# Layer 1's values as packed stationary tiles, with their halves added by VectorE

## What was changed

Layer 1's values lie as packed tiles: for each head one stationary tile of 128 keys whose 128 columns are the 64 high and the 64 low columns. The high and the low probabilities are multiplied with that tile, and the rest of the keys, high and low probabilities stacked on partitions, with one more tile. A head's product then has two halves of 64 rows; ScalarE copies one half of each head to SBUF (OB), VectorE adds the other (OS), ScalarE rounds the sum (OH) and GpSimd makes its low part (OL, VectorE before). ScalarE's copies of the remaining probabilities (RH) are halved. In the preparation, Wq and Wo arrive and are split in pieces by VectorE, where GpSimd made the low part of Wo; values are scattered by GpSimd alone, and the low rows come by DMA; the first tiles of layer 1 are loaded into its ring and their first products are made in the preparation. Layer 0's preparation loads the tiles of block 1 early and has some jobs in another order. The last tiles' normalization is made in part by ScalarE and VectorE. The offsets differ.

```diff
 UNIT[1]
-        dict(S=-3.6, M=-2.6, E=-2.1, NR=-1.3, NP=-2.5, PT=-0.2))
+        dict(S=-3.5, M=-2.8, E=-2.4, NR=-1.6, NP=-2, PT=-0.1))
 DUO[1]
-       dict(PR=2.5, RH=3.1, RL=4.3, PV=(4.6, 5.2), OH=(5.4, 5.8), OL=(6.3, 6.3)))
+       dict(PR=2.7, RH=3.2, RL=3.9, PV=(3.9, 5.3), OB=(5, 5.3), OS=(5.3, 6.2), OH=(5.8, 6.6), OL=(6, 6.5)))
 QUAD[1]
-        dict(WO=2.9, each=0.1, RD=6.2))
+        dict(WO=3.2, each=0.1, RD=4.8))
...
+def packed_values(l, b, first, low):
+    columns = slice(HD, 3 * HD) if low else slice(0, 6 * HD)
+    return l["v"][:, b, first:first + KC, columns].rearrange("p u (e x) -> p u e x", e=2)[:, :, :, 0:HD]
...
 PV, TensorE
+                    for e in range(2):
+                        out = bank[:, BLOCK * e:BLOCK * e + BLOCK]
+                        nc.tensor.matmul(out, v[:, P * e:P * e + P], high[:, e, :], start=True, stop=False)
+                        nc.tensor.matmul(out, v[:, P * e:P * e + P], low[:, e, :], start=False, stop=False)
+                        last = nc.tensor.matmul(out, v[:, 2 * P + P * e:3 * P + P * e], rest[:, n % RESTS, j, :], start=False, stop=True)
+                    last.then_inc(s["pv_done"], 1)
+                    continue
                 for e in range(2):
                     vh, vl = (v[:, first + HD * e:first + HD * e + P] for first in (0, V_LOW))
                     product(nc, bank, (vh, vl), (high[:, e, :], low[:, e, :]), start=(e == 0), stop=False)
-                last_high, last_low = (x[:, n % RESTS, j, :] for x in rest) if quads else (high[:, 2, :], low[:, 2, :])
...
 RH, ScalarE
-                    for again in range(2):
-                        last = nc.scalar.activation(rest[0][HD * again:HD * again + HD, n % RESTS, o, :],
-                                                    bank_of["PR", n, 0][HD * o:HD * o + HD, 0:BLOCK], ACT.Copy)
+                    rows = slice(HD * o, HD * o + HD)
+                    last = nc.scalar.activation(rest[rows, n % RESTS, o, :], bank_of["PR", n, 0][rows, 0:BLOCK], ACT.Copy)
 OB, ScalarE
+                for e in range(2):
+                    rows, others = (slice(HD * x, HD * x + HD) for x in (e, 1 - e))
+                    last = nc.scalar.activation(gathered[rows, k % 2, :], bank_of["PV", n, j][others, BLOCK * e:BLOCK * e + BLOCK], ACT.Copy)
+                last.then_inc(s["O_crossed"], 1)
 OS, VectorE
+                for e in range(2):
+                    rows = slice(HD * e, HD * e + HD)
+                    x = gathered[rows, k % 2, :]
+                    last = nc.vector.tensor_tensor(x, bank_of["PV", n, j][rows, BLOCK * e:BLOCK * e + BLOCK], x, ALU.add)
+                last.then_inc(s["O_summed"], 1)
 OL, GpSimd
+                nc.gpsimd.tensor_tensor(low, gathered[:, it.nth % 2, :], high.bitcast(F32), ALU.subtract).then_inc(s["O_split"], 1)
...
 preparation of layer 1
-        pool.wait_ge(split, 3)
-        nc.gpsimd.tensor_tensor(l1["wo"][1][:], sto, l1["wo"][0][:].bitcast(F32), ALU.subtract)
+        def wo_low(i):
+            dve.wait_ge(split, 2 * PIECES + i + 1)
+            high, low = (w[:, 2 * i:2 * i + 2, :] for w in l1["wo"])
+            nc.vector.tensor_tensor(low, piece_of(i), high.bitcast(F32), ALU.subtract).then_inc(split, 1)
+        for j in range(TILES):
+            sp.dma_start(l1["ring"][:, j, :], x_tile(j)).then_inc(k_out, 16)
...
 last tiles
+            elif it.kind == "RQ" and last_by_others(it, layer) == "scalar":
+            elif it.kind == "RS" and last_by_others(it, layer) == "vector":
+            elif it.kind == "RT" and last_by_others(it, layer) == "vector":
```

More of the change, by code:

```diff
@@ L143, in places @@
             for kind, offs in TILE[layer].items():
-                if layer or n or kind not in ("LD", "LN", "LP"):
+                if layer or n > 1 or n == 1 and kind != "LD" or kind not in ("LD", "LN", "LP"):
                     add(at + offs[j], kind, n, j)
@@ L160, in places, with last_by_others, last_beta @@
             it.before = last.get(it.bank)
-            last[it.bank] = (DRAINED[it.kind], it.nth + 1)
+            drained = DRAINED[it.kind]
+            last[it.bank] = (drained if isinstance(drained, str) else drained[layer], it.nth + 1)
             users += 1
     return put
+def last_by_others(it, layer):
+    if layer == 0 or it.n < NBLK - 1:
+        return None
+    return {("RQ", 1): "scalar", ("RS", 1): "vector", ("RT", 0): "vector", ("RT", 1): "vector"}.get((it.kind, it.j))
+def last_beta(kind, layer, n, j):
+    return layer == 1 and kind == "RT" and n == NBLK - 1 and j == 0
 def in_turns(x):
@@ L341, in main_values, with scatter_packed @@
     return l["v"][:, b, first:first + KC, start:start + 2 * P].rearrange("p u (e x) -> p u e x", e=2)[:, :, :, 0:HD]
+def packed_values(l, b, first, low):
+    columns = slice(HD, 3 * HD) if low else slice(0, 6 * HD)
+    return l["v"][:, b, first:first + KC, columns].rearrange("p u (e x) -> p u e x", e=2)[:, :, :, 0:HD]
+def scatter_packed(l, first, rest):
+    for low in range(2):
+        x = rest[HD * low:HD * low + HD, :]
+        for b in range(BATCH):
+            for e in range(2):
+                src = x[GAP * b:GAP * b + REM, :].rearrange("p (u e d) -> p u e d", e=2, d=HD)[:, :, e, :]
+                at = 2 * P + P * e + HD * (low ^ e)
+                yield l["v"][GAP * e:GAP * e + REM, b, first:first + KC, at:at + HD], src
 def scatter_rest(l, first, rest):
@@ L391, in early_keys @@
     return last
[L394 to L408, removed]
 def prepare_layer0(nc, ctx, sem, a, keep, l0, x_tile):
@@ L423, in prepare_layer0 @@
     win = wt[:, 1]
-    product_out, g1, b1 = (wt[:, 3, i, :] for i in range(1, 4))
+    product_out, g1, b1 = nat[:, KC + 3, :], l0["mod"][:, 0, :], l0["mod"][:, 1, :]
     wb = sb("wb", [P, KC], F32)
@@ L455, in prepare_layer0 @@
     jobs += [("wT", r) for r in range(KC, 2 * KC)] + [("keys", u) for u in range(KC)]
[L456 to L458 removed]
+    jobs += [("aa", 0), ("wprogT", 0), ("mean", 0)] + [("wT", r) for r in list(range(2 * KC, NQKV)) + list(range(NQKV, NQKV + KC))]
+    jobs += [("mod", 0), ("mod", 1)] + [("wT", r) for r in range(KC)] + [("xT", j) for j in range(TILES)] + [("values", 2), ("wu", 0)]
+    jobs += [("queries", 0), ("values", 0), ("queries", 1), ("values", 1), ("queries", 2), ("ubias", 0)]
     after_job = {job: n + 1 for n, job in enumerate(jobs)}
@@ L850, in scan_and_prepare_layer1 @@
     jobs = [("keys", u) for u in range(U)]
-    jobs += [("values", (g, half)) for half in range(W // D) for g in (2, 0, 1)]
+    jobs += [("values", x) for x in ((2, 0), (2, 1), (0, 0), (1, 0), (0, 1), (1, 1))]
     FIRST_VALUES = U
@@ L881, in _ @@
     def _(sp):
-        sp.dma_start(stq, a["Wq"].rearrange("(k p) n -> p k n", p=P)).then_inc(wq_in, 16)
+        for i in range(PIECES):
+            sp.dma_start(piece_of(i).rearrange("p a n -> p (a n)"), a["Wq"][P * i:P * i + P, :]).then_inc(wq_in, 16)
         for half in range(2):
@@ L888, in _ @@
         sp.dma_start(l1["bo"][:], load_row(a["bo"])).then_inc(small_in, 16)
-        sp.wait_ge(split, 2)
-        sp.dma_start(sto, a["Wo"].rearrange("(k p) n -> p k n", p=P)).then_inc(wo_in, 16)
+        wo = a["Wo"].rearrange("(k p) n -> p k n", p=P)
+        for i in range(PIECES):
+            sp.wait_ge(split, PIECES + i + 1)
+            sp.dma_start(piece_of(i), wo[:, 2 * i:2 * i + 2, :]).then_inc(wo_in, 16)
         sp.wait_ge(keys_kept, U)
@@ L894, in _ @@
                 sp.dma_start(k_dram[:, :, part, half, :], late[:, :, part, half, :]).then_inc(k_out, 16)
-        sp.wait_ge(k_out, 16 * 4)
+        for half in range(W // D):
+            sp.wait_ge(zeroed, CLEARED + 8 * (half + 1))
+            rows = l1["v"][:, :, KC * half:KC * half + KC, 2 * P:VW].bitcast(F32)
+            for b in range(BATCH):
+                sp.dma_start(rows[HD:P, b], rows[0:HD, b]).then_inc(k_out, 16)
+        sp.wait_ge(split, 4 * PIECES)
+        for j in range(TILES):
+            sp.dma_start(l1["ring"][:, j, :], x_tile(j)).then_inc(k_out, 16)
+        sp.wait_ge(k_out, 16 * (4 + 4 + TILES))
     @block.gpsimd
@@ L906, in _ @@
         pool.wait_ge(consts, 2)
[L907 to L912, removed]
-        pool.wait_ge(split, 3)
-        nc.gpsimd.tensor_tensor(l1["wo"][1][:], sto, l1["wo"][0][:].bitcast(F32), ALU.subtract)
+        zero.then(nc.gpsimd.memset(l1["v"][0:HD, :, :, 2 * P:VW].bitcast(F32), 0.0))
+        for half in range(W // D):
+            pool.wait_ge(rest_ready, half + 1)
+            for dst, src in scatter_packed(l1, KC * half, rest):
+                zero.then(nc.gpsimd.tensor_copy(dst, src))
     @block.tensor
@@ L922, in scan_step, with first_tiles @@
                              start=True, stop=True).then_inc(z_ready, 1)
+        def first_tiles():
+            for j in range(TILES):
+                nc.tensor.matmul(FIRST_SS[j][:], hu[:, 0, j, 1:1 + CHUNKS], keep["cc"][:], start=True, stop=True)
         def before(t):
@@ L931, in piece @@
             if k == 0:
-                last_user = n - len(JOB_BANKS)
```

(80 more changed lines are left out.)

76 lines of the change are left out of this document (48 added, 28 removed).

## The program it belongs to

```python
q = (Q @ Wq + bq).reshape(b, lq, H, D_K)          # H = 16, D_K = 64, 2 x 2048 queries
k = (K @ Wk + bk).reshape(b, lk, H, D_K)          # lk = 154 keys
v = (V @ Wv + bv).reshape(b, lk, H, D_V)
scores = jnp.einsum('bqhd,bkhd->bhqk', q, k) / jnp.sqrt(jnp.float32(D_K))
scores = jnp.where(mask[:, None, None, :] == 0, -jnp.inf, scores)
alpha = jax.nn.softmax(scores, axis=-1)
out = jnp.einsum('bhqk,bkhd->bqhd', alpha, v).reshape(b, lq, H * D_V)
out = out @ Wo + bo + Q
return _layernorm(out, gamma, beta)
```

## Where the time went without the edit

| | |
|---|---|
| time, median of 3 (lowest, highest) | 1224.51 us (1224.29, 1227.15) |
| the profiled execution: its time, its span | 1223.22 us, 1221.4 us |
| mean granted clock of TensorE | 0.985 of full speed |
| busy in the span: TensorE, its weight loads | 95%, 86% |
| busy in the span: VectorE, ScalarE, GpSimd | 75%, 70%, 62% |
| in 600 to 1100 us (inside layer 1): TensorE | 499.83 of 500 us, clock 1.00 |
| in 600 to 1100 us: VectorE, ScalarE, GpSimd | 361.29, 364.91, 284.39 us |
| in 480 to 500 us (preparation): TensorE, VectorE, ScalarE, GpSimd | 14.90, 19.16, 3.63, 12.40 of 20 us |
| in 500 to 520 us: TensorE, VectorE, ScalarE, GpSimd | 8.88, 10.71, 3.37, 3.14 of 20 us |
| chain that ended last | TensorE 53% of the span, no other engine over 2% |

### Its profile

The page is one execution under the profiler, slowest core; times in us unless marked ns, Lnnn a source line. Parts: engine busy times, 40 slices in busy tenths (PEclk is TensorE's granted clock), DMA queues, the critical chain, the costliest instruction groups (busy, mean ns, idle before and its releaser), DMA issues.

```text
span 1221.4 us, 27743 instructions
## 1 busy us (share of the span) xinstructions
PE 1163.6 (95%) x8126; PEld 1054.8 (86%) x8126; DVE 920.9 (75%) x2940; ACT 858.5 (70%) x2787; POOL 753.9 (62%) x1459
## 2 busy tenths in 40 slices
PE   6979999999999989489999999999999999999995
PEld 5679999999999866279999999999999999999994
DVE  6779989999988838766776777777677777767774
ACT  5478788888878715176776777777677777777773
POOL 4367888888887761333644654664565566456556
PEclk9989999999999999799999999999999999999998
DMA  8033212212211123421112211212321121121110
GB/s 250 26 132 119 79 62 70 79 62 70 78 62 54 61 88 118 74 52 45 54 33 61 62 34 50 62 53 67 89 56 38 53 62 44 40 62 53 40 36 35
DMA packets 62876, 81.38 MB, mean 67 GB/s; under 512 B 15671, under 2 KB 35411, under 8 KB 62727
## 3 DMA queue, kind: packets, MB, share of 16 engines
q1 hardware_dynamic: 61646, 79.35, 22.2%
q10 hardware_dynamic: 1081, 0.26, 0.1%
HBM read 44.76 MB, written 18.04 MB: 51 GB/s over the span
## 4 chain that ended last, share of the span: by engine, by line
PE 53%; POOL 2%; DMA 1%; issue 1%; DVE 1%; ACT 1%; SPq 0%; POOLq 0%; DVEq 0%; ACTq 0%
PE bank L199 12%; PE bank L201 12%; PE bank L200 12%; PE bank L1268 4%; PE bank L1257 4%; PE bank L1254 3%; PE bank L1229 2%; PE bank L1290 1%; PE bank L1275 1%; PE bank L1289 1%; PE bank L1220 1%; DMA ring_l<-x_dram 1%; POOL normed_l L1535 0%; POOL ring_l L1565 0%; SPq L1191 0%
## 5 line engine op out<-in xcount | busy, mean ns | idle before, releaser
L1535 POOL TENSOR_TENSOR normed_l<-probs_l,inv_l 128x256 f32<-128x256 f32 x384 | 236.3, 615 | 303.8 <-DVE inv_l L1459 301.1
L1384 ACT ACTIVATE probs_l<-bank,least_l 128x154 f32<-128x154 f32 x768 | 291.8, 390 | 26.0 <-DVE least_l L1447 17.4
L199 PE MATMUL bank<-xT_high,wq_high 128*128 128x256 f32 x768 | 225.3, 293 | 3.8 <-DVE xT_low L1419 3.7
L201 PE MATMUL bank<-xT_high,wq_low 128*128 128x256 f32 x768 | 217.2, 283 | 0.0
L200 PE MATMUL bank<-xT_low,wq_high 128*128 128x256 f32 x768 | 216.6, 282 | 0.0
L199 PE MATMUL bank<-wo_high,catT_high_l 128*128 128x512 f32 x384 | 172.1, 448 | 0.8 <-DVE ring_l L1485 0.8
L1350 ACT ACTIVATE qT_stacks<-bank,nbq 128x512 fp32r<-128x512 f32 x128 | 88.1, 688 | 116.0 <-PE bank L201 116.0
L1268 PE MATMUL bank<-ident,normed_l 128*128 128x128 f32 x896 | 161.3, 273 | 0.0
L1384 ACT ACTIVATION_READ_ACCUMULATOR probs_l<-bank,least_l 128x1 f32 x768 | 157.9, 206 | 0.0
L1452 DVE CUSTOM_DVE_ANT_0 bank<-bank,mask 128x154 f32<-128x154 f32 x512 | 151.5, 338 | 3.7 <-PE bank L1257 3.7
L199 PEld LDWEIGHTS bank<-xT_high,wq_high 128*128 128x128 f32 x768 | 146.7, 191 | 5.7 <-issue 4.5
(11 more groups left out here) (229 smaller groups left out, 3185.6 us busy)
## 6 DMA issues: line engine op xcount, KB each, us to landing
qT_stacks<-qT_stacks SPq DMA_DIRECT2D x256, 64.0 KB, 2.0
fresh<-in_x_dram SPq DMA_DIRECT2D x32, 256.0 KB, 2.8
ring_l<-in_x_dram SPq DMA_DIRECT2D x32, 256.0 KB, 3.1
x_dram<-out_l SPq DMA_DIRECT2D x32, 256.0 KB, 2.0
ring_l<-x_dram SPq DMA_DIRECT2D x32, 256.0 KB, 2.9
y_dram<-ring_l SPq DMA_DIRECT2D x32, 256.0 KB, 2.3
room<-in_W_qkv_dram SPq DMA_DIRECT2D x3, 1024.0 KB, 12.4
room<-in_Wk_dram SPq DMA_DIRECT2D x1, 2048.0 KB, 7.9
```

What stands on the lines that cost most here:

```text
L199: nc.tensor.matmul(out, sh, mh, start=start, stop=False)
L201: return nc.tensor.matmul(out, sl, mh, start=False, stop=stop)
L1384: last = nc.scalar.activation(probs[:, it.nth % PROBS, SECOND * h:SECOND * h + KEYS], S[it.nth % 2][:, KEYS * h:KEYS * h + KEYS], ACT.Exp, ...
L1535: nc.gpsimd.tensor_tensor(y[:, 0:2 * P].rearrange("p (h k) -> p h k", h=2), mains, by.unsqueeze(2).to_broadcast([P, 2, MAIN]), ALU.mult)
```

## On the chip

The edit saved 2.7% of the run time.

The changed kernel takes 1191.78 us, the median of four runs (1190.24 to 1193.33). The kernel before took 1224.40 us beside it (1222.67 to 1227.15). The ratio is 0.9732 with a 95% interval of 0.9709 to 0.9754, so the kernel is 2.7% or about 32.6 us faster. The forecast was 1189 us, within 1174 to 1205.

The account below looks back on a forecast made before the run. TensorE was taken to set the pace in layer 1. Summed from the old time, 1224.5 - 30.7 (matmuls) - 4 (start of layer 1) - 2.5 (tail) + 3 (new waits) = 1190 us; likeliest 1189, range 1174 to 1205.

Parts of the forecast that it names:

- saving by matmuls: Layer 1, product with the values: two fewer matmuls of 0.12 us for each of 128 pairs, 30.7 us saved on TensorE's path.
- claim that no other engine becomes the limit: Layer 1, pair of 5.1 us: ScalarE and VectorE about 4.26 us each (84%), GpSimd about 3.6; none becomes the limit.
- fear that every pair would make TensorE wait half a microsecond: Layer 1, longer chain per pair: 64 us come back against 37 saved, about 1251 us; chance of slower 0.05.
- term of new waits: Layer 1, two more steps from a pair's product to the output weights: 3 us of new waits allowed.
- term of the start of layer 1: Start of layer 1: first tile's load moves into the preparation, whose VectorE work grows; 4 us gained.
- low half of Wo: Preparation: VectorE's work grows by this half, counted within the 4 us gain at the start of layer 1.
- load of layer 1's first tile: Start of layer 1: this load stands on the chain with 3.71 us and moves into the preparation.
- The tail: End of the kernel: GpSimd's passes of 1.26 us and more go to ScalarE and VectorE, about 2.5 us gained.

## Afterwards

### Why the prediction was right in sum, and where its steps missed

The forecast of 1189 us was 2.8 us from the measured 1191.78, and its range held it. The main cause of the gain is the one it named: TensorE sets the pace of layer 1, and 256 matmuls of 256 columns are gone. With just these matmuls put back the changed kernel took 1215.71 us, 23.9 us more.

The saving by matmuls was forecast as two matmuls of 0.12 us in each of 128 pairs, 30.7 us. Undisturbed blocks of eight pairs went from 42.84 to 41.07 us, which for 16 blocks is 28.3 us; put back, a single matmul cost 0.117 us. The mechanism held, and the size within a tenth.

The claim that no other engine becomes the limit held for the full stretch: in 600 to 1100 us TensorE is busy 495.71 us, VectorE 86%, ScalarE 81% and GpSimd 72% of the time, and more matmuls made the blocks longer by their full price. The fear that every pair would make TensorE wait half a microsecond for its longer way to the output weights did not come true there: of TensorE's 4.3 us of idle time in that stretch, 4.17 are one wait at the change of batches. At the end of layer 1, where no later block has work for it, it waited 0.90 us for this way.

The term of new waits failed: 3 us were allowed, and about 9 came. Some 6 us of them lie at the change of batches and were not foreseen. One queue issues 48 transfers of keys there at about 0.63 us each, with the transfers of the queries, stores and loads between. A finished tile waited 6.57 us for its store, the next tile's load came after it, and VectorE and then TensorE stood; the block took 47.98 us instead of 41.07. With a third of the key transfers (the second batch's scores made in part with the first batch's keys) it took 40.95 us and the kernel 1184.57 us, so these transfers are needed for the stall. They are not enough: in the kernel before a store there waited 8.75 us and the block lost 0.6 us. The shorter period is not the main cause either: with the two matmuls for a pair put back the period was 42.94 us, and the block still lost 4.3 us. The changed order of the pieces leaves 5.5 us, where 12.3 were, from the end of a tile to the next use of its place, so a late store is felt at once; that is read from the traces and was not tried alone.

The other 3 us lie at the end of layer 1. TensorE stood 3.7 us behind GpSimd there, against 0.7 before: 0.90 us for the longer way and 2.8 us for the normalized remaining probabilities. GpSimd, which the forecast had at 3.6 us for a pair and took for no limit, is what TensorE waits for once no other work is left.

The term of the start of layer 1 was too small, and its reasoning had the wrong sign in one part: the low half of Wo was counted as a burden on VectorE, and 4 us in all as the gain. The preparation is 5.95 us shorter and the way from there to layer 1's first sum 3.92 us, of which an estimated 1 us (four pairs at 0.22 us) is by matmuls. Moving the low half of Wo to VectorE, done alone in the kernel before, made it 3.6 us faster. GpSimd's subtraction of 8.82 us had held a cast of VectorE for 8.51 us that otherwise takes 0.43; VectorE does the subtraction itself in 4.42 us. The Trainium skill, "SBUF — State Buffer", section "Who interferes with whom", says of VectorE's two-port modes (which a copy or cast can enter when its operands meet the conditions for them) that "Whoever issues first gets the shared pair for the whole instruction; the other fully blocks". By that rule the trace agrees: GpSimd's subtraction started first (490.15 against 490.74 us), and the cast ended 0.28 us after it (499.25 against 498.97 us). In which mode the cast ran, no row tells. The long cast stood in the profile before, and no step of the forecast asked why one of its kind took twenty times as long as its like.

The load of layer 1's first tile, which stood on the chain with 3.71 us, was forecast to be the gain of that stage, and it is part of it: put back at the start of layer 1, it made the stretch from the end of layer 0 to layer 1's first sum 3.2 to 4.2 us longer than in the kernels that load it early, and the kernel 1.9 us slower (3.3 by the ratios to the kernel before).

Layer 0 was left out of the sum, and it gave 4.84 us, all of it before its first sum of output weights (105.33 to 100.50 us). Before, VectorE waited 3.2 us for block 1's tiles at the head of its queue, with the first maxima behind it. Loading these tiles late again lost 3.3 us of that in the trace, though the time rose by 0.3 us only. Where the remaining 1.5 us come from was not tried; the changed order of the preparation's jobs is one candidate.

The tail gained 1.8 us where 2.5 were forecast.

So the sum came out nearly right in part by luck, because misses cancelled. From its first sum of the output weights to the 63rd of 64, layer 1 gained 15.4 us where the forecast had 30.7 less 3 for all of layer 1; layer 0, the preparation and the way to the first sum gained 14.7 us where it had 4.

### What to carry to other kernels

When one engine sets the pace, price a removed instruction by the distance of starts and check it by putting just that instruction back. Then go through every in-order queue that already runs late in some stage, DMA issue queues above all, and count how long each buffer has between its last use and its next: a new order that halves that time can turn a lateness that cost nothing into a stall. And look in the old profile for an instruction that takes many times as long as its like: moving the work that blocks it can be worth more than the work itself costs.

### What the runs showed of the hardware that was not expected

- A VectorE cast of 128x512 within SBUF took 8.51 us beside a GpSimd subtraction of 8.82 us, and 0.43 us without it. GpSimd was slower beside VectorE too: in the changed kernel, eight small casts of values took 3.62 us beside VectorE's small pieces of the keys, and 7.88 us in a stretch whose first 5.2 us VectorE spent on subtracting Wo's low part.
- An issue of the queue took 0.32 to 0.35 us for a single transfer after a pause, and about 0.63 us each in the rows of six key transfers.
- After TensorE stood 4.17 us its matmuls of 256 columns started 0.21 us apart instead of 0.12, and the granted clock of 855 to 865 us was 0.66.
